# Vision tower on eight cores: row pieces ahead of the weights, convolution halves on two banks, and new places for the chain steps

### What is the reference?

```python
# x: (16, 128, 60, 108) f32; 20 x 36 = 720 tokens of 128 channels an image
h = unfold(x, 7x7, stride 3, pad 3) @ W.T + b            # convolution of 49 taps
h = h + attn0(layernorm(h))      # 8 heads of 16, rope on q and k, softmax, out projection
t = layernorm(h)
t = layernorm2(t + attn1(t)) * g + b                     # second attention, no rope
probs = softmax(t @ gate_W + gate_b); e = argmax(probs)  # 8 experts, one for each token
h = h + probs[e] * (gelu(t @ W1[e] + b1[e]) @ W2[e] + b2[e])
```

### Which lines change?

Seven things change together. The three row pieces of the first half are loaded ahead of the weights, whose first chunk now has 4 taps; SyncE waits for the second piece before it issues the second chunk and for the first chunk before it issues the third. The two halves of an image's convolution add up in banks CV and O instead of both in CV. The steps of the first chain are spread over taps 49 to 129 of all 196, where before they stood at taps 4 to 27 of the second image. Splits of rows are reordered on VectorE to match. The list of empty rows (3.1 MB) and the ids are loaded behind the stacking of heads. The fill of ones into the second stack moves from unit 0 to the end of the convolution. The tile groups and the places of the chain steps have new values.

```diff
-GROUPS = ((0, 4), (4, 3), (7, 3), (10, 3))
+GROUPS = ((0, 2), (2, 4), (6, 4), (10, 3))
-W_CHUNKS = ((0, 8), (8, 16), (16, 24), (24, 32), (32, 40), (40, TAPS))
+W_CHUNKS = ((0, 4), (4, 12), (12, 20), (20, 30), (30, 40), (40, TAPS))
-FIRST_AT = {"mean.0": 4, "mean.1": 5, "var.0": 11, "var.1": 12, "q.0": 18, "qp.0": 19, "k.0": 20, "kp.0": 21, "v.0": 22,
-            "q.1": 23, "qp.1": 24, "k.1": 25, "kp.1": 26, "v.1": 27}
-MAX0_AT, MAX0_TAPS = 52, 38
-ROWS_AFTER = 6
+FIRST_AT = {"mean.0": 49, "var.0": 54, "q.0": 64, "qp.0": 65, "k.0": 70, "kp.0": 68, "v.0": 65, "mean.1": 103, "var.1": 108,
+            "q.1": 113, "qp.1": 116, "k.1": 129, "kp.1": 129, "v.1": 129}
+CONSTS_AT = 54
+MAX0_AT, MAX0_TAPS = 149, 41
+ROWS_AFTER = 9
-AHEAD = (0, 0, 0, 0, 0, 0, 2, 0)
+AHEAD = (0, 0, 1, 0, 0, 0, 1, 0)
...
+FIRST_HEADS = heads_table()
+
+
 def first_heads(t):
 
-    ready = {j: next(tap for tap in range(2 * TAPS) if HEAD_MAXIMA * (j + 1) - 1 in first_max(tap)) + ROWS_AFTER for j in range(GH)}
-    return [j for j in range(GH) if min(ready[j], 2 * TAPS) == t]
+    return FIRST_HEADS.get(t, [])
...
 PE_AT = (
-    {"mean.0": (0, 0), "mean.1": (1, 0), "var.0": (2, 0), "var.1": (3, 0), "q.0": (3, 1), "qp.0": (4, 0),
+    {"mean.0": (0, 0), "mean.1": (0, 1), "var.0": (2, 0), "var.1": (3, 0), "q.0": (3, 1), "qp.0": (4, 0),
      "k.0": (4, 1), "kp.0": (5, 0), "v.0": (5, 1), "q.1": (6, 0), "qp.1": (6, 1), "k.1": (7, 0), "kp.1": (7, 1),
-     "v.1": (8, 1)},
-    {"out.0": (-3, 1), "mean.0": (-2, 0), "var.0": (0, 0), "q.0": (1, 0), "k.0": (2, 0), "out.1": (3, 0),
-     "mean.1": (4, 0), "var.1": (4, 1), "v.0": (5, 1), "q.1": (7, 0), "k.1": (7, 0), "v.1": (9, 1)},
-    {"out.0": (-2, 0), "mean.0": (-2, 1), "var.0": (0, 1), "out.1": (3, 0), "mean.1": (4, 0), "var.1": (4, 1),
-     "tokens.0": (5, 1), "tokens.1": (8, 0), "gate": (8, 1), "rank": (12, 1), "move.0": (18, 0), "move.1": (20, 0),
-     "move.2": (20, 1), "move.3": (21, 1), "resid.0": (0, 1), "resid.1": (2, 1)},
-    {"out.0": (-3, 0), "mean.0": (-2, 1), "var.0": (-1, 1), "out.1": (2, 1), "mean.1": (3, 0), "var.1": (4, 1),
-     "tokens.0": (5, 1), "tokens.1": (6, 0), "gate": (8, 1), "rank": (9, 0), "move.0": (11, 1), "move.1": (14, 1),
-     "move.2": (17, 0), "move.3": (20, 0), "resid.0": (-10, 0), "resid.1": (-9, 1)},
+     "v.1": (8, 0)},
+    {"out.0": (-3, 1), "mean.0": (-2, 0), "var.0": (-1, 1), "q.0": (1, 0), "k.0": (2, 0), "out.1": (2, 1),
+     "mean.1": (4, 0), "var.1": (4, 1), "v.0": (5, 1), "q.1": (6, 1), "k.1": (7, 0), "v.1": (8, 1)},
+    {"out.0": (-2, 0), "mean.0": (-1, 0), "var.0": (0, 1), "out.1": (2, 1), "mean.1": (4, 0), "var.1": (4, 1),
+     "tokens.0": (6, 1), "tokens.1": (8, 0), "gate": (9, 1), "rank": (12, 1), "move.0": (18, 1), "move.1": (20, 1),
+     "move.2": (20, 1), "move.3": (22, 0), "resid.0": (1, 0), "resid.1": (2, 0)},
+    {"out.0": (-3, 0), "mean.0": (-2, 1), "var.0": (-1, 1), "out.1": (2, 1), "mean.1": (3, 1), "var.1": (4, 0),
+     "tokens.0": (5, 1), "tokens.1": (6, 0), "gate": (7, 0), "rank": (8, 0), "move.0": (11, 0), "move.1": (11, 0),
+     "move.2": (14, 1), "move.3": (19, 0), "resid.0": (-9, 0), "resid.1": (-8, 0)},
 )
...
 POOL_AT = (
-    {"normalise.0": (3, 0), "normalise.1": (3, 0), "rest.0": (6, 0), "low.0": (7, 0), "rest.1": (8, 1),
-     "low.1": (10, 1)},
-    {"normalise.0": (1, 1), "rest.0": (2, 1), "low.0": (5, 1), "normalise.1": (4, 1), "rest.1": (7, 0),
-     "low.1": (8, 0)},
-    {"normalise.0": (0, 0), "normalise.1": (6, 0), "scatter": (16, 0)},
-    {"normalise.0": (-2, 0), "normalise.1": (3, 1), "scatter": (9, 1)},
+    {"normalise.0": (2, 0), "normalise.1": (4, 1), "rest.0": (5, 1), "low.0": (6, 1), "rest.1": (8, 1),
+     "low.1": (10, 0)},
+    {"normalise.0": (-3, 0), "rest.0": (2, 0), "low.0": (5, 1), "normalise.1": (4, 0), "rest.1": (7, 0),
+     "low.1": (7, 1)},
+    {"normalise.0": (1, 1), "normalise.1": (6, 1), "scatter": (17, 1)},
+    {"normalise.0": (-3, 1), "normalise.1": (2, 1), "scatter": (8, 0)},
 )
...
     for i in range(B):
         for half in range(2):
-            use(f"conv{i}.{half}", "CV")
-    for t in range(2 * TAPS):
+            use(f"conv{i}.{half}", ("CV", "O")[half])
+    for t in range(2 * B * TAPS):
         for step, n in first_chain(t):
             use(f"{step}0.0.{n}")
         for n in first_max(t):
             use(f"max0.{n}")
         for name in row_uses(0, first_heads(t)):
             use(name)
-    for name in row_uses(0, first_heads(2 * TAPS)):
+    for name in row_uses(0, first_heads(2 * B * TAPS)):
         use(name)
...
             load_rows(0, 0, 0)
             load_rows(0, 0, 1)
+            load_rows(0, 0, 2)
             load_weights(0)
-            load_rows(0, 0, 2)
+            sp.wait_ge(raw_in[1], 16)
             for c in range(1, len(W_CHUNKS)):
+                if c == 2:
+                    sp.wait_ge(w_in[0], 16)
                 load_weights(c)
             for name in LOADS:
                 sp.dma_start(K[name][:], consts[name]).then_inc(consts_loaded, 16)
             for m, hf in ((0, 1), (1, 0), (1, 1)):
                 for c in range(CH):
                     load_rows(m, hf, c)
-            for i in range(B):
-                sp.dma_start(sorted_rows[i][:, :], consts["empty"][i]).then_inc(emptied, 16)
-                sp.dma_start(ids[:, i, :], consts["ids"][:, i, :]).then_inc(ids_in, 16)
             stack_heads(sp, 0, 0)
             for u in range(0, UNITS - 2, 2):
                 stack_heads(sp, *unit_stacked(u))
                 load_late(LATE_EXPERTS[u // 2])
+            for i in range(B):
+                sp.dma_start(sorted_rows[i][:, :], consts["empty"][i]).then_inc(emptied, 16)
+                sp.dma_start(ids[:, i, :], consts["ids"][:, i, :]).then_inc(ids_in, 16)
             for i in range(B):
...
                 if tap == TAPS - 1:
-                    last.then_inc(full["CV"], 1)
+                    last.then_inc(full[slot(use)], 1)
 
             def mean(l, i, hf):
                 use = f"mean{l}.{i}.{hf}"
                 if l == 0:
-                    pe.wait_ge(read["CV"], filled(f"conv{i}.{hf}"))
+                    conv = f"conv{i}.{hf}"
+                    pe.wait_ge(read[slot(conv)], filled(conv))
                 else:
                     pe.wait_ge(read["CV"], filled(f"out{l}.{i}.{hf}"))
                 free(use)
...
             pe.wait_ge(cleared, CLEARED)
-            for hf in range(2):
-                for tap in range(TAPS):
-                    conv_tap(0, hf, tap)
-            pe.wait_ge(consts_loaded, ALL_CONSTS)
-            for t in range(2 * TAPS):
-                conv_tap(1, t // TAPS, t % TAPS)
+            for t in range(2 * B * TAPS):
+                conv_tap(t // (2 * TAPS), t // TAPS % 2, t % TAPS)
+                if t == CONSTS_AT:
+                    pe.wait_ge(consts_loaded, ALL_CONSTS)
                 for step, hf in first_chain(t):
                     if step == "mean":
                         mean(0, 0, hf)
@@ -770,7 +786,7 @@
                     maxima(0, n)
                 for j in first_heads(t):
                     max_rows(0, j)
-            for j in first_heads(2 * TAPS):
+            for j in first_heads(2 * B * TAPS):
...
-            evac_conv(0, 0)
-            evac_conv(0, 1)
             for hf in range(2):
+                evac_conv(0, hf)
                 inverse_deviation(0, 0, hf)
-            for hf in range(2):
                 high(0, 0, hf)
                 middle(0, 0, hf)
             evac_conv(1, 0)
-            for t in range(2 * TAPS):
+            for t in range(2 * B * TAPS):
                 for j in first_heads(t):
                     rows(0, j)
             evac_conv(1, 1)
-            for j in first_heads(2 * TAPS):
+            for j in first_heads(2 * B * TAPS):
                 rows(0, j)
...
             dve.wait_ge(cleared, X_CLEARED)
-            split_rows(0, 0, 0)
-            split_rows(0, 0, 1)
-            split_weights(0)
-            split_rows(0, 0, 2)
-            for c in range(1, len(W_CHUNKS)):
+            for c in range(CH):
+                split_rows(0, 0, c)
+            for c in range(len(W_CHUNKS)):
                 split_weights(c)
             dve.wait_ge(cleared, CLEARED)
             dve.wait_ge(consts_loaded, ALL_CONSTS)
-            for m, hf in ((0, 1), (1, 0)):
-                for c in range(CH):
-                    split_rows(m, hf, c)
+            for c in range(CH):
+                split_rows(0, 1, c)
             centre(0, 0, 0)
-            centre(0, 0, 1)
             for c in range(CH):
-                split_rows(1, 1, c)
+                split_rows(1, 0, c)
             for hf in range(2):
+                if hf:
+                    centre(0, 0, 1)
+                    for c in range(CH):
+                        split_rows(1, 1, c)
                 for name in PIECES:
                     if name == "v":
                         values(0, 0, hf)
...
             ones(0)
-            normalise(0, 0, 0)
```

(32 more changed lines are left out.)

### What did one profiled run look like?

One profiled execution on the slowest core, in us unless ns is written; L12 is line 12 of the kernel. 1 busy time (PEld: TensorE's weight loads), 2 busy tenths in 40 slices (PEclk: granted clock), 3 DMA queues, 4 the chain that ended last, 5 costly groups with the idle time before them and its releaser, 6 DMA issues.

```text
span 551.1 us, 9530 instructions; the slowest of 8 cores (543.3 to 551.1 us)
## 1 busy us (share of the span) xinstructions
PE 465.6 (84%) x3030; PEld 317.5 (58%) x3030; DVE 325.4 (59%) x699; ACT 277.2 (50%) x677; POOL 139.3 (25%) x265
## 2 busy tenths in 40 slices
PE   0799998999998799998999988998979397781993
PEld 0799987988754344454444543443545146781883
DVE  3848046468588388686695874967853014561462
ACT  3100010201366766877777787676756384741452
POOL 3030001401226412235111343122213202444343
PEclk9999999999999999999999999999988697996897
DMA  8965109433000133300333003330000600005210
GB/s 220 290 156 170 52 1 161 134 72 67 9 2 2 24 68 69 120 1 19 71 68 122 2 1 68 72 101 2 1 1 20 144 10 6 18 28 139 48 32 24
DMA packets 22883, 36.01 MB, mean 65 GB/s; under 512 B 6092, under 2 KB 17260, under 8 KB 22738
## 3 DMA queue, kind: packets, MB, share of 16 engines
q1 hardware_dynamic: 21426, 32.31, 23.9%
q0 software_dynamic: 1408, 3.09, 1.9%
HBM read 23.45 MB, written 6.30 MB: 54 GB/s over the span
## 4 chain that ended last, share of the span: by engine, by line
PE 59%; DVE 10%; ACT 10%; issue 8%; DMA 7%; POOL 4%; DVEq 0%; SPq 0%; ACTq 0%; POOLq 0%
PE ring L559 25%; PE CV L559 24%; PE O L559 9%; ACT P L883 4%; DVE rm L1069 4%; DMA parts<-x 2%; POOL sorted_rows L1387 2%; DMA tile_rows<-sorted_rows 2%; DMA raw<-x 1%; DMA sorted_rows<-tok_rows,slots 1%; POOL rmp L1309 1%; ACT stack_second L875 1%; ACT P L912 1%; DVE x_parts L1010 1%; PE CV L725 1%
## 5 line engine op out<-in xcount | busy, mean ns | idle before, releaser
L1069 DVE TENSOR_REDUCE rm<-ring 120x1 f32<-120x360 f32 x384 | 184.1, 525 | 72.9 <-PE ring L559 69.3
L883 ACT ACTIVATE P<-ring 120x360 f32<-120x360 f32 x384 | 154.1, 477 | 60.6 <-PE ring L559 56.8
L559 PE MATMUL CV<-x_parts,wch 128*128 128x360 f32 x392 | 117.0, 366 | 19.5 <-DVE x_parts L1012 17.3
L559 PE MATMUL ring<-stack_second 96*120 96x360 bf16 (+1 forms) x384 | 99.7, 338 | 5.3 <-ACT P L883 3.9
L559 PE MATMUL ring<-big 96*120 96x360 bf16 (+1 forms) x384 | 98.2, 326 | 5.2 <-ACT P L883 2.7
L559 PEld LDWEIGHTS CV<-x_parts,wch 128*128 128x128 f32 x392 | 74.3, 195 | 23.6 <-issue 19.9
L559 PEld LDWEIGHTS ring<-stack_second 96*120 96x120 bf16 (+1 forms) x384 | 48.3, 135 | 56.1 <-issue 31.8
L559 PEld LDWEIGHTS ring<-big 96*120 96x120 bf16 (+1 forms) x384 | 48.8, 132 | 44.0 <-issue 22.3
L559 PE MATMUL CV<-x_parts,wcl 128*128 128x360 f32 x196 | 67.4, 344 | 0.0
L1309 POOL CAST rmp<-rm 120x6 bf16<-120x6 f32 x96 | 20.2, 211 | 152.7 <-DVE rm L1078 119.3
L912 ACT ACTIVATE P<-ring,b 128x120 f32<-128x120 f32 x104 | 29.0, 366 | 35.7 <-PE ring L559 25.9
(11 more groups left out here) (140 smaller groups left out, 470.7 us busy)
## 6 DMA issues: line engine op xcount, KB each, us to landing
raw<-x SPq DMA_DIRECT2D x8, 594.0 KB, 5.4
big<-parts SPq DMA_DIRECT2D x96, 45.0 KB, 2.1
stack_second<-parts SPq DMA_DIRECT2D x96, 45.0 KB, 2.1
w<-c_w SPq DMA_DIRECT2D x16, 256.0 KB, 3.7
sorted_rows<-c_empty SPq DMA_DIRECT2D x2, 1572.2 KB, 19.6
big<-w_conv SPq DMA_DIRECT2D x5, 512.0 KB, 12.5
tile_rows<-sorted_rows SPq DMA_DIRECT2D x6, 362.8 KB, 7.1
raw<-x SPq DMA_DIRECT2D x3, 540.0 KB, 3.7
```

The source lines that it names most:

```text
L559: return nc.tensor.matmul(out_ap, lhsT, rhs, start=start, stop=stop, skip_group_check=True, **kw)
L883: nc.scalar.activation(P[n % NP][:, j % 2, :], half(use)[0:KB, :], ACT.Exp, scale=SCALE).then_inc(read[slot(use)], 1)
L1069: nc.vector.tensor_reduce(rm[u % 2][:, n // 2, n % 2:n % 2 + 1], half(use)[0:KB, :], AX.X, ALU.max).then_inc(read[slot(use)], 1)
```

### How fast was the old version?

| | |
|---|---|
| median of 3 runs | 553.31 us (551.04 to 553.33) |
| the profiled execution's own time | 552.92 us |
| its span, slowest core | 551.1 us |
| spans of the 8 cores | 543.3 to 551.1 us |
| TensorE / VectorE / ScalarE / GpSimd busy | 84% / 59% / 50% / 25% |

### Faster or slower?

The kernel now needs 1.6% less time.

| | before | after |
|---|---|---|
| median | 552.89 us (551.04 to 553.33, 4 runs) | 543.89 us (542.80 to 544.94, 4 runs) |
| ratio to before | | 0.9843 (95% interval 0.9811 to 0.9875) |
| profiled execution | 552.92 us | 542.80 us |
| its span, slowest core | 551.1 us | 541.0 us |
| spans of the 8 cores | 543.3 to 551.1 us | 533.6 to 541.0 us |

The kernel is 9.0 us (1.6%) faster. Four executions on record, of 558 to 582 us, ran with cores of one die at a lower granted clock; the ratios and medians here leave them out.

What follows compares the result with a forecast made beforehand. TensorE was taken as the bound, nearly gapless in the convolution and about 92% busy in later attention, so only its waits could yield gains: 553.3 - 6.8 (convolution with start) - 3 (end) = 543.5 us, range 537 to 550.5.

Steps and rivals of the forecast that it cites:

- the convolution part: Whole convolution, start included: 6.8 us to be gained, from the start, two banks, the spread chain, earlier row splits and the moved list.
- Earlier start: Kernel start: with three row pieces ahead of a four-tap first weight chunk, TensorE should start about 2.5 us earlier than 17.3.
- The start is given back at the second half: Convolution's second half: rows behind the constants, held back by SyncE's new waits, return most of the start's gain; 0.5 us credited.
- Two banks, the spread chain and the late list, 6.3 us: Rest of convolution: banks remove 2.2 us behind evictions, spread chain 2.1 us behind rope step, earlier splits and moved list 2 us.
- The list of empty rows, part of a term of 2 us: Late convolution: moving the 3.1 MB list out, with earlier row splits, ends the last piece's late arrival; 2 us together.
- Attention, counted as nothing: Middle of the kernel: new places move waits of under 1 us each; nothing counted, give or take 3 us.
- The end, 3 us: Two gathers: smaller first group, image 0's move later and image 1's scatter earlier should hide about 3 of 20.3 us waiting.
- The far case of 557 us: Slower case: SyncE's waits delay constants and second rows 6 us, places cost attention 5 us more than gains; slower had 0.06.

### Why the time came out as predicted, and not for the reasons given

The forecast was 543.5 us (537 to 550.5), made of 6.8 us from the convolution part, nothing from attention and 3 us from the end. The kernel took 543.89 us, 9.0 us less than before. **The main cause is the new places of the last chains and the new tile groups, not the convolution**: with all places and groups put back and the whole new convolution part kept, the kernel took 550.9 us, 0.9988 (0.9963 to 1.0013) of the time before. Of the 10.1 us by which the cores' mean span fell, 8.1 went with the places and groups. The convolution part, forecast at 6.8 us, gave 2.0 us of the cores' mean span; attention, forecast at nothing, gave 3.5 us; the end, forecast at 3 us, gave 4.6 us. The total was right by luck: one term was too large and two were too small by about the same.

- **Earlier start: right, slightly too large.** TensorE was to start 2.5 us sooner and did so 1.9 us sooner on the mean (16.7 to 14.8 us), with the three row pieces ahead of a first weight chunk of four taps.
- **The start is given back at the second half: right, and larger than credited.** The argument was that the rows of the second half stand behind the constants on SyncE's queue and that SyncE's new waits hold both back. The last of these rows was split at 46.1 us on the mean, where it had been 44.1, while TensorE finished the first half 1.9 us sooner. TensorE then waited 3.6 us on average (1.8 to 6.0), where before it hardly waited for these rows (0.1 us), and the granted clock fell to its lower level, 1.2 GHz, for 3.0 us a core about there. So start and second half together, credited with a gain of 0.5 us, lost about 1.5 us in idle time alone. With two of these row pieces issued ahead of the 28 constants that wait shrank to 0.4 us, the convolution from 127.1 to 122.8 us and the kernel to 539.51 us. What held the rows was SyncE's own issuing: on the mean it issued the constants from 13.1 to 29.3 us, and the rows landed 6.2 us after their own issue. Before the change it issued the constants from 7.5 to 27.3 us, so with its two new waits it began them 5.5 us later and reached the rows 2.0 us later. A kernel without these two waits was not tried. The Trainium skill, "DMA: Bandwidth & Descriptors", section "Queues, rings and completion order", says that SyncE's transfers share one queue row and that each DMA engine takes descriptors in ring order. The trace is in line with that where the pieces stand right behind the weight chunks: issued at 12 to 15 us, they landed 11.3 to 13.6 us later. But that order is not what held them behind the constants.
- **Two banks, the spread chain and the late list, 6.3 us: the step that failed.** The waits that these were to remove did vanish: 2.2 us for ScalarE's evictions, which nearly every core had, and 2.1 us for VectorE's rope step. But the sum counted one wait twice. In the kernel before, VectorE got the late last row piece at 90.2 us after 4.06 us of waiting, ran the rope step behind it, and TensorE's wait for that step ended at 94.4 us. This was one event, priced at 2.1 us for the step and at 2 us for the piece. It was also the slowest core's: the step cost TensorE 2.1 to 2.3 us in three cores and 0.8 us in a fourth, and in the other four (1, 3, 4 and 7), where the piece was not late, TensorE had no idle time at all between 72 and 100 us. On the mean of the cores TensorE was idle for 3.2 us in the whole convolution before the change (2.1 for the evictions, 0.9 for the step) and for 3.6 us after it. The removed waits and the new one ahead of the second half cancel: 127.2 against 127.1 us. The part was worth having only once that new wait was gone: then TensorE was idle for 0.4 us. What each of its parts brings alone (second bank, spread chain) was not tried.
- **The list of empty rows, part of a term of 2 us: right in kind, by a longer road.** Loaded early again in the new kernel, it made the last row piece late in four cores, VectorE's rope step late behind it and the stacking of heads late behind that, and TensorE waited 1.6 to 2.0 us there, 1.0 us on the mean of all cores. The convolution was 2.1 us longer in the trace. The kernel took 544.54 us, so by time the effect can't be told from zero.
- **Attention, counted as nothing: mis-sized.** Up to unit 6 that is exact: 224.5 us before and after. Unit 6, where image 0's layer norm and gate are placed, went from 42.8 to 39.3 us. About 1.0 us was idle time; 2.3 us was busy time for the same matmuls. In the kernel before, all eight cores fell to the lower clock in it, for 4.3 us on the mean, beginning at 398 to 406 us, in seven of them 0.9 to 2.2 us after the first of the gate's narrow matmuls; after the change none did. With image 0's chain alone put back the kernel took 548.58 us and unit 6 42.0 us: 41.0 us, 1.7 us more of waits, in the four cores whose clock stayed up, and 41.7 to 43.4 us in the four whose clock fell. Which entry of that chain does it (the gate stands one step later) was not separated.
- **The end, 3 us: right in kind, too small.** Around the first gather (scatter to the last exp) 3.1 us were gained and ahead of the second scatter 1.6 us: 4.7 us. TensorE's wait for the first gather fell from 8.7 to 1.6 us and for the second from 12.6 to 9.1 us. With the tile groups alone put back the first stage lost 2.1 us of it; with image 0's chain put back, 2.0 us; with image 1's chain put back (but for its moves) the kernel took 545.79 us and lost about 1.9 us. From the second scatter to the end nothing changed (57.3 and 57.4 us), though its wait was shorter: the tile that now runs inside the wait was only taken from ahead of the scatter, and that stage is where its time shows.
- **The far case of 557 us** was not worked out: 553.3 + 6 + 5 is 564.3 us, and the prediction does not say which gains it sets against that.

### What carries over to other kernels?

Read a wait in every core before it goes into a sum, and follow it back to what began it: the slowest core's wait of 2 us behind a late transfer was absent in four of the seven others, and it stood in the sum twice, once for the transfer and once for the step behind it. A transfer that is needed soon must be issued ahead of many small ones on the same queue (here the 28 took SyncE 16 us to issue), and an earlier start upstream only moves the wait to the next transfer in that queue. Where work is moved under a gather's latency, count the stage that it leaves, not the wait that it fills: here the two gather waits fell by 10.6 us and the stages around them by 4.6.

### What did the runs show of the hardware?

The granted clock fell to its lower level inside attention, with TensorE 88% busy (37.61 of 42.60 us in the slowest core before), in all eight cores. The slowest:

```profile
371.90:414.50 42.60, 37.61 (x251) 18.78 (x248) 28.85 (x69) 28.07 (x69) 7.92 (x24) 0.96 0.01 2
```

The busy time at the mixed clock was 2.3 us above that at full clock on the mean. With image 0's steps half a step to two and a half steps elsewhere it stayed up through all of unit 6. That moved the fall more than it removed it: 3 to 4 us into unit 7 the clock fell in one core with the whole change and in seven with the second half's rows ahead of the constants, where the stage took no longer for it (8.5 and 8.6 us). With image 0's steps put back it fell in unit 6 in four cores and 3.6 to 4.0 us into unit 7 in the other four.

With the whole change it also fell, from 44 to 47 us on, at the wait ahead of the convolution's second half: for 3.4 us in three cores and 6.8 us in two, and not in the three cores that waited least (1.8 to 2.3 us; the others 3.5 to 6.0 us). In the other kernels waits of 2.5 to 3.0 us there were followed by a fall in some cores and by none in others. The Trainium skill, "TensorE: Matmul & The Clock Gate", section "Part 1: The HAM clock gate", says that the default level is 1.2 GHz and that a busy engine is granted 2.4 GHz. For the fall at 44 to 47 us the trace agrees: behind the long waits the clock was down, and with them gone it was never down there. In unit 6 no idle time over 0.8 us stood in the 18 us ahead of the fall, in any of the eight cores of the kernel before, so that sentence alone does not foresee this one. The same section of the Trainium skill also tells of a kernel that paused briefly but often between groups of matmuls and whose clock swung between the two levels, which is nearer to it. No run here shows what sets it.

The late last row piece was issued 0.4 us ahead of the 3.1 MB list, on the same queue. It took 6.6 to 8.2 us to land in four cores of the kernel before, 8.6 to 8.9 us in four cores of the new kernel with the list early, and 3.6 to 4.0 us in all others; in the whole change, with the list moved away, it took 3.6 to 4.0 us in every core. In both kernels the four late cores are those whose timestamps begin first in the trace, within 0.4 us of one another; the others begin 0.2 to 12 ms later. Whether the lists of several cores get in each other's way was not tested.
